# Second expert weights gathered from f32, the last sixth of wmod spread over the chunks, token rows gathered earlier

## The edit

- The second weights are no longer cast ahead into DRAM. The gathers of `w2` read the f32 input itself and cast on the way into SBUF, with indices 512 higher (`vidx`).
- The 48 casts left, those of `w1`, are issued four per chunk for chunks 2 to 13.
- The last sixth of wmod is loaded in eight pieces into the buffer `ez`, one a chunk; TensorE multiplies each piece in that chunk and VectorE sums them. Before, all eight were loaded after attention.
- Token rows are gathered five slots ahead instead of three.
- The loads of expert 7's weights, `first_w1(1)` and `first_w2(1)`, are placed elsewhere in GpSimd's order.

```diff
-    w2g_d = w2b_d.rearrange("(r c) n -> r (c n)", c=2)
+    w2g_d = w2_d.rearrange("(r c) n -> r (c n)", c=2)
...
-        mst3 = [at("mst3%d" % k, 1024, BF16, o_U + k * 2048)[0] for k in range(8)]
+        mst3, _ = at("mst3", 1024, BF16, o_ez)
...
                 def precast(n0, n1):
                     for n in range(n0, n1):
-                        m = 8 + n // 2
-                        src, dst = (w1_d, w1b_d) if n % 2 == 0 else (w2_d, w2b_d)
-                        g.dma_start(out=dst[(m - 8) * 128:(m - 7) * 128, :].rearrange("(a b) n -> b a n", b=16),
-                                    in_=src[m * 128:(m + 1) * 128, :].rearrange("(a b) n -> b a n", b=16)
+                        g.dma_start(out=w1b_d[n * 128:(n + 1) * 128, :].rearrange("(a b) n -> b a n", b=16),
+                                    in_=w1_d[1024 + n * 128:1152 + n * 128, :].rearrange("(a b) n -> b a n", b=16)
                                     ).then_inc(d_pre, 16)
...
-                precast(0, 5)
                 for i in range(1, 15):
                     O, Rr = i - 1, i - 2
                     residual(O, 0)
                     residual(O, 1)
-                    precast(5 + (i - 1) * 7, min(5 + i * 7, 2 * NPRE))
+                    if 3 <= i < 11:
+                        g.wait_ge(a_gl, 2 * (i + 1) + 2)
+                        g.dma_start(out=mst3, in_=wmod_d[(i - 3) * 128:(i - 2) * 128, 5120:6144]).then_inc(d_m3, 16)
+                    if 2 <= i < 14:
+                        precast(4 * (i - 2), 4 * (i - 1))
...
-                g.wait_ge(a_Sb, 8 * 15)
-                for k in range(8):
-                    g.dma_start(out=mst3[k],
-                                in_=wmod_d[k * 128:(k + 1) * 128, 5120:6144]).then_inc(d_m3, 16)
                 residual(14, 0)
...
-                        in_offset=bass.IndirectOffsetOnAxis(widx[:, c:c + 1], 0),
-                        bounds_check=weights_end, oob_is_err=False).then_inc(d_w2[QUEUE[s]][j], 16)
+                        in_offset=bass.IndirectOffsetOnAxis(vidx[:, c:c + 1], 0),
+                        bounds_check=w2_end, oob_is_err=False).then_inc(d_w2[QUEUE[s]][j], 16)
...
                 gather_rows(1)
                 gather_rows(2)
-                g.wait_ge(d_pre, 16 * 2 * NPRE)
+                gather_rows(3)
+                g.wait_ge(t_g, 64)
+                first_w1(1, (0, 1))
+                g.wait_ge(d_pre, 16 * NPRE)
                 for j in range(4):
                     g.wait_ge(t_w1, j + 1)
                     gather_w1(NEXT[0], j)
-                g.wait_ge(t_g, 64)
-                first_w1(1, (0, 1))
+                g.wait_ge(t_T2, 1)
+                g.wait_ge(v_meta, 1)
+                gather_rows(4)
                 g.wait_ge(d_yst, 16 * NCH)
                 g.wait_ge(d_dump, 64)
                 for s in range(NSLOT):
-                    if s + 3 < NSLOT:
-                        if s > 0:
-                            g.wait_ge(t_T2, s)
-                            g.wait_ge(v_meta, s)
-                        gather_rows(s + 3)
+                    if s + 5 < NSLOT:
+                        g.wait_ge(t_T2, s + 2)
+                        g.wait_ge(v_meta, s + 2)
+                        gather_rows(s + 5)
...
-                    if s == 0:
-                        first_w1(1, (2, 3))
                     if NEXT[s] is not None:
                         for j in range(4):
                             g.wait_ge(t_w2, 4 * s + j + 1)
                             gather_w2(NEXT[s], j)
-                    if s < 2:
-                        first_w2(1, (2 * s, 2 * s + 1))
+                    if s == 0:
+                        first_w1(1, (2, 3))
+                    if s == 1:
+                        first_w2(1)
...
+                def mod3_piece(k):
+                    pe.wait_ge(d_m3, 16 * (k + 1))
+                    for cc in range(8):
+                        mm = pe.matmul(R[1][:, 16 + cc:17 + cc], mst3[:, cc * 128:(cc + 1) * 128],
+                                       siluc[:, k:k + 1], start=True, stop=True)
+                    mm.then_inc(t_m3, 1)
...
-                pe.matmul(SA[:, 0:8], identb, zcols[:, 0:8], start=True, stop=False)
-                pe.wait_ge(d_m3, 128)
-                for k in range(8):
-                    for cc in range(8):
-                        mm = pe.matmul(SA[:, cc:cc + 1], mst3[k][:, cc * 128:(cc + 1) * 128],
-                                       siluc[:, k:k + 1], start=False, stop=(k == 7 and cc == 7))
-                mm.then_inc(t_m3, 1)
...
+                    if 3 <= i < 11:
+                        ve.wait_ge(t_m3, i - 2)
+                        if i == 3:
+                            chained(ve.tensor_copy(out=modc[:, 40:48], in_=R[1][:, 16:24]))
+                        else:
+                            chained(ve.tensor_tensor(out=modc[:, 40:48], in0=modc[:, 40:48],
+                                                     in1=R[1][:, 16:24], op=ALU.add))
```

More of the change, by code:

```diff
@@ L83, in build_program @@
     w1b_d = nc.dram_tensor("w1b", [6144, 2048], BF16).ap()
-    w2b_d = nc.dram_tensor("w2b", [6144, 2048], BF16).ap()
     rows_d = nc.dram_tensor("xrows", [NE * CAP, ROW // 2], I32).ap()
     w1g_d = w1b_d.rearrange("(r c) n -> r (c n)", c=2)
-    w2g_d = w2b_d.rearrange("(r c) n -> r (c n)", c=2)
+    w2g_d = w2_d.rearrange("(r c) n -> r (c n)", c=2)
     with contextlib.ExitStack() as st:
@@ L189, in build_program @@
         val, pad = tab("val", 40), tab("pad", 40)
-        gidx, widx = tab("gidx", 40, I32), tab("widx", 160, I32)
+        gidx, widx, vidx = tab("gidx", 40, I32), tab("widx", 160, I32), tab("vidx", 160, I32)
         gate, geq, sidx = tab("gate", 4), tab("geq", 4), tab("sidx", 4, I32)
@@ L454, in _ @@
                 weights_end = g.to_reg(3071)
+                w2_end = g.to_reg(4095)
                 def gather_rows(s):
@@ L795, in _ @@
                         rank(Rr)
+                    if 3 <= i < 11:
+                        mod3_piece(i - 3)
                 pe.wait_ge(v_qeT, 16)
@@ L981, in _ @@
                     if has(P):
+                        if 4 <= i < 12:
+                            act.wait_ge(t_m3, i - 3)
                         for hf in range(2):
@@ L1452, in _ @@
                                                 op0=ALU.mult, op1=ALU.add))
-                ve.tensor_tensor(out=v3(widx, 4), in0=b3(wof, 4), in1=b2(wbase, 40),
-                                 op=ALU.add).then_inc(v_tab, 1)
+                chained(ve.tensor_tensor(out=v3(widx, 4), in0=b3(wof, 4), in1=b2(wbase, 40),
+                                         op=ALU.add))
+                ve.tensor_single_scalar(out=vidx, in_=widx, scalar=512.0,
+                                        op=ALU.add).then_inc(v_tab, 1)
                 def slot_columns(s):
@@ L1478, in _ @@
                 slot_meta(0)
-                ve.wait_ge(t_m3, 1)
-                clamp(modc[:, 40:48], SA[:, 0:8])
+                clamp(modc[:, 40:48], modc[:, 40:48])
+                ve.wait_ge(a_Sb, 8 * (NCH - 1))
                 for k in range(8):
```

## The program it belongs to

```python
mod = (_silu(c) @ wmod).reshape(8, 6, 1, -1)
sa, ca, ga, sb, cb, gb = (mod[:, k] for k in range(6))     # ga, gb: abs at least 0.25
h = _layernorm(x) * (1 + ca) + sa
x = x + ga * gated_linear_attention(h)                     # 4 heads, chunked recurrence
h = _layernorm(x) * (1 + cb) + sb
probs = softmax(h @ router_w); top_v, top_i = top_k(probs, 2)
gate = top_v / sum(top_v)
for e in range(8):                                         # 1024 -> 2048 -> 1024
    out += gate[:, e] * (gelu(h @ w1[:, e]) @ w2[e])
x = x + gb * out
```

## Where the time went without the edit

| | before |
|---|---|
| time, median of 3 runs | 1460.34 us (1456.82 to 1535.72) |
| the profiled execution: time | 1472.65 us |
| its span, slowest core | 1471.1 us (the other cores 1428.0 to 1453.3) |
| TensorE busy (matmul) | 1256.9 us, 85% |
| VectorE, ScalarE, GpSimd busy | 664.4, 436.9, 563.4 us |
| DMA moved | 212.63 MB, 145 GB/s on average |

### One profiled run, no edit

How to read it: one execution, slowest core, us unless ns; L and a number is a source line. 1 busy time by engine, 2 the same in 40 slices (tenths; PEclk the granted TensorE clock), 3 DMA queues, 4 the chain that set the end, 5 groups by cost and what they waited for, 6 DMA issues and landing times.

```text
span 1471.1 us, 23593 instructions; the slowest of 8 cores (1428.0 to 1471.1 us)
## 1 busy us (share of the span) xinstructions
PE 1256.9 (85%) x7555; PEld 612.2 (42%) x7555; DVE 664.4 (45%) x1724; ACT 436.9 (30%) x865; POOL 563.4 (38%) x614
## 2 busy tenths in 40 slices
PE   1358899999999999999930988999999999999995
PEld 1114444444444444444410434444444444444442
DVE  0104556666767676666662322333332323332331
ACT  1114545555555555555400101111111111111110
POOL 5000131112222222221320546666666666666642
PEclk9967899999999999999965999999999999999999
DMA  9999989999999999999997697435874774364246
GB/s 170 173 176 168 184 116 132 135 128 131 130 124 136 136 134 135 135 129 124 149 183 142 102 164 228 106 57 163 255 175 103 214 241 97 44 218 94 48 119 183
DMA packets 84342, 212.63 MB, mean 145 GB/s; under 512 B 41437, under 2 KB 41821, under 8 KB 75008
## 3 DMA queue, kind: packets, MB, share of 16 engines
q0 software_dynamic: 78464, 192.86, 76.7%
q1 hardware_dynamic: 5760, 18.26, 4.1%
HBM read 522.74 MB, written 88.67 MB: 416 GB/s over the span
## 4 chain that ended last, share of the span: by engine, by line
PE 70%; DMA 9%; DVE 8%; issue 6%; POOL 2%; ACT 2%; another core or an unknown queue 1%; DVEq 1%; ACTq 0%; POOLq 0%
PE R L864 18%; PE R L605 17%; PE SA L890 8%; PE SB L890 8%; PE R L612 6%; PE T L579 4%; DMA wqk<-WqkT 3%; PE O L579 2%; DMA xrows<-rowl,posi 2%; DMA y<-yb,sidx 2%; DVE U L1116 1%; DVE sg L1123 1%; DMA rg<-xrows,gidx 1%; PE O L562 1%
## 5 line engine op out<-in xcount | busy, mean ns | idle before, releaser
L1069 ACT ACTIVATE he<-R 128x512 bf16<-128x512 f32 x156 | 90.6, 597 | 585.2 <-PE R L864 376.5
L422 POOL DMA_INDIRECT xrows<-row,posi x28 | 28.6, 1023 | 366.4 <-DVE posi L1238 329.7
L864 PE MATMUL R<-wqk,hT 128*128 128x512 bf16 x640 | 158.0, 388 | 10.8 <-issue 4.9
L1134 DVE TENSOR_SCALAR hT<-T,modc 128x128 bf16<-128x128 bf16 x440 | 115.9, 337 | 106.9 <-PE T L579 78.5
L864 PE MATMUL R<-wg,hT 128*128 128x512 bf16 x608 | 145.0, 379 | 4.8 <-issue 3.8
L605 PE MATMUL R<-wqk,hT 128*128 128x512 bf16 x512 | 121.8, 393 | 14.9 <-DMA wqk<-WqkT 14.9
L605 PE MATMUL R<-wv,hT 128*128 128x512 bf16 x512 | 120.6, 384 | 15.3 <-DMA wv<-WvT 14.8
L1503 DVE SCALAR_TENSOR_TENSOR yb<-SA,gate,gbc 128x512 f32<-128x512 f32 x39 | 29.3, 751 | 222.0 <-PE SB L890 138.8
L890 PE MATMUL SA<-wv,heT 128*128 128x512 bf16 x320 | 123.0, 385 | 6.6 <-DMA wv<-w2b,widx 5.0
L1496 DVE COPY heT<-O 128x1024 bf16<-128x1024 bf16 x78 | 53.1, 689 | 161.7 <-remote 118.3
L890 PE MATMUL SB<-wv,heT 128*128 128x512 bf16 x320 | 123.0, 384 | 1.9 <-issue 1.8
(11 more groups left out here) (233 smaller groups left out, 1933.8 us busy)
## 6 DMA issues: line engine op xcount, KB each, us to landing
w1b<-w1t POOLq DMA_DIRECT2D x48, 512.0 KB
w2b<-w2t POOLq DMA_DIRECT2D x48, 512.0 KB
xb<-x SPq DMA_DIRECT2D x16, 512.0 KB, 14.5
y<-xb SPq DMA_DIRECT2D x16, 512.0 KB, 13.5
wo<-wmod POOLq DMA_DIRECT2D x8, 768.0 KB, 73.0
wo<-wmod POOLq DMA_DIRECT2D x8, 512.0 KB, 19.6
wqk<-WqkT POOLq DMA_DIRECT2D x8, 512.0 KB, 40.6
wv<-WvT POOLq DMA_DIRECT2D x8, 512.0 KB, 60.9
```

The costliest lines, as they stand in the source:

```text
L422: g.indirect_dma_start(out=rows_d, out_offset=bass.IndirectOffsetOnAxis(posi[:, k:k + 1], 0), in_=(row[c % 3] if c < 14 else rowl[c - 14]) ...
L864: mm = pe.matmul(R[(4 * s + j) % 3], hT2[s % 2][:, k * 128:(k + 1) * 128], w1q[q][:, w0:w0 + 512], start=(k == 0), stop=(k == 7))
L1069: act.activation(out=he[s % 2][:, j * 512:(j + 1) * 512], in_=R[(4 * s + j) % 3], func=AF.Gelu).then_inc(a_he, 1)
L1134: mm = ve.tensor_scalar(out=dst[:, k * 128:(k + 1) * 128], in0=src[:, k * 128:(k + 1) * 128], scalar1=col(c_scale, k), scalar2=col(c_bias, ...
```

## Timing with the edit

Change in run time: +2.6%.

The changed kernel is slower: 1503.01 us median against 1465.58 us, 10 runs of each, ratio 1.0259 with a 95% interval of 1.0217 to 1.0301. In some executions of either kernel the cores of one die run at a lower clock; the ratio leaves these out, and since cores 2 and 3 were so disturbed in the profiled execution (1545.5 us, span 1544.0 us), the traces are read on cores 6 and 1, which were not. Of cores 0, 1 and 4 to 7, core 6 lost least: 19 us of span, where the median of the kernel lost 37 us.

What follows compares the result with a forecast made beforehand. TensorE was taken to bound attention and nearly the expert stage, with a queue-bound wait between. About minus 30 us from the turn, expert 7's loads and low clock, plus 8 us for f32 gathers, gave 1438 us, range 1414 to 1462.

Steps and rivals of the forecast that it cites:

- The turn: Between attention and experts: last row scatter lands near 780 instead of 801 us, minus 21 us; about minus 30 in sum.
- Expert 7's loads: Expert stage: reordering the loads of expert 7 should take away the 5.0 us wait for a second-weight gather.
- The length of the f32 transfer: Change of expert: 4.2 MB of second weights take 24 us from f32, against 14 us from bf16.
- Ten us more per change of expert mostly hide behind a slot of each queue: Expert stage: the longer f32 gather adds ten us per change of expert, mostly hidden behind a slot of each queue.
- plus 8 us: Expert stage: cost added for f32 gathers not fully hidden, given existing second-weight waits and the slowest core's last landing.
- The rival of the prediction: Expert stage: both queues change expert in neighbouring slots, last weights late, 20 us three times, 1490 us; chance of slower 0.05.

## Afterwards

### Why the prediction was wrong

The prediction was 1438 us, within a range of 1414 to 1462 us; the kernel became 2.6% slower. The main cause is that the second weights of an expert, read as f32, take 22 to 26 us instead of 13 us in GpSimd's one queue. With the gathers turned to a bf16 array and all else of the change kept, the kernel took 0.978 of the time of before (on another chip) instead of 1.026. The difference of the two ratios is 4.8% of the time before, about 70 us, lost by the f32 gathers on a gain of 2.2% by the rest. The changed kernel itself was not run on that chip; there the kernel before with the f32 gathers and only the casts of first weights took 1.032, and the changed kernel with GpSimd's old order 1.019.

- **The turn: right.** The prediction took 21 us from the earlier landing of the last row scatter, and some 30 us with the rest. The first expert slot started 28 us earlier on core 6 (806 to 778 us) and 21 us earlier on core 1. The last row scatters landed in 4.6 us instead of 34.5 us. The rest of the change without the f32 gathers gave 2.2%, about 32 us.
- **Expert 7's loads: half right.** A wait of 5.0 us for a second-weight gather should go, by another place of these loads in GpSimd's order; on core 6 it fell from 3.7 to 0.9 us. But the loads now stand ahead of an empty gather of first weights, which moves nothing, and TensorE waited 6.8 us for that one.
- **The length of the f32 transfer: right.** 24 us were forecast, 22 to 26 us measured. The Trainium skill, "DMA: Bandwidth & Descriptors", section "Where 436 GB/s comes from", gives about 358 GB/s of HBM for one core as the limit of a load. By that page 8.4 MB of f32 would take an estimated 23 us. The trace agrees with the time, 22 to 26 us, but not with the figure as a limit: gathers from bf16 moved 408 GB/s from 1270 to 1280 us on core 6. No run here tells the limit of the reads from the speed of the cast.
- **"Ten us more per change of expert mostly hide behind a slot of each queue", plus 8 us: this step failed.** It set the longer transfer against the slot of the other queue that lies between two uses of a buffer, and didn't ask when the transfer can start. Before, it started as the buffer came free: on core 6 the last of the four gathers of second weights was issued 0.8 us after that in nearly every slot. In the changed kernel it was issued 4.4 to 10.5 us after it at six of the seven changes of expert. The long transfer made GpSimd itself late: a scatter of output rows behind it in the queue landed only with its end (22 us after its issue at one change of expert), and GpSimd waits for that landing ahead of its next scatter, 91.0 us in seven times on core 6, up to 16.9 us. With the bf16 array it stood there once, for 16.3 us. It then catches up slowly, since the issues of one slot take it 13.6 us of a slot's 15.2 us. Late start and longer transfer together became waits: 28.8 us for second weights on core 6, against 2.8 us. At the two of these changes where the gathers came only 4.4 and 6.3 us late the longer transfer did hide, as was forecast. No run of the changed kernel's order issued the f32 gathers on time, so how much of the loss would go with that is open.
- **The clock was left out of that sum.** The 8 us had no term for matmuls at a lower clock. Behind the stops matmuls ran at the lower of the two clock levels, 1.2 GHz. The mean granted clock of the expert stage fell from 0.99 to 0.95 on core 6, and its 3428 matmuls were busy 16.5 us longer. This is a third of the 47 us by which the stage grew (622 to 669 us).
- **The rival of the prediction**, 1490 us, had both queues change expert in neighbouring slots and the weights of the last slot late, 20 us a time, three times over. The last slot was one of the places: one queue takes the last two slots in succession, and on core 6 TensorE stopped four times in the last product, 12.3 us in all (4.39, 3.05, 2.75, 2.07). The size was another: at three other changes of expert the stops of that queue summed to 4.7 to 6.0 us each, and the other queue stopped for 0.9 us in all.
- **What this account leaves open.** On core 1 the expert stage grew by 55 us. Waits for second weights grew by only 8.3 us there, while idle time of TensorE without any wait in the profile grew by 20.9 us. Whether that idle time comes from the f32 transfers isn't shown.

With half of the rows of each f32 gather left out, a transfer took 13 us again and the ratio was 0.978. So the length decides, not reading f32 as such. With GpSimd's old order put back, the ratio was 1.019 (1.0143 to 1.0245), still slower than before. TensorE then waited 50.0 us for token rows and 12.9 us for second weights in `wo` on core 6, all of it in the last slot; at the other changes of expert the gathers of second weights were issued at most 4.8 us after their buffer was free, and none of them stopped TensorE. The long transfer in an in-order queue delays what is next behind it, and of the two orders of issue tried here each only chose what that was.

### What to carry to other kernels

Before a transfer is made longer, read from the timeline the time between its actual issue and its first use, not the time between two uses of the buffer. Then ask what else stands behind it in the same queue and who waits for that: here the issuing engine itself waited for a scatter behind the long transfer, and the next gathers came up to 10.5 us late. Fewer bytes in all are no gain if the bytes that stay move to a place without slack: here 25 MB less were moved (212.63 to 187.46 MB, counted as written, so a gather from f32 counts as one from bf16), for some 10 us more at each change of expert, and the time got worse. To each new stop of TensorE add the matmuls that follow at the lower clock; here that was 16.5 us on 30.5 us of idle time.

### What the runs showed of the hardware

On core 1 of the changed kernel TensorE had stretches in which matmuls without a wait started 1.46 us apart, where 0.22 us is usual (start, us, matmul, idle before):

```profile
1110.71 0.38 PE L890 MATMUL SB<-wo,heT 128*128 128x512 bf16 x1
1111.26 0.38 PE L890 MATMUL SA<-wo,heT 128*128 128x512 bf16 x1 [0.16 <-issue]
1112.71 0.38 PE L890 MATMUL SB<-wo,heT 128*128 128x512 bf16 x1 [1.08 <-issue]
1114.17 0.38 PE L890 MATMUL SA<-wo,heT 128*128 128x512 bf16 x1 [1.08 <-issue]
```

Such idle time, put down to "issue", came to 40.6 us on core 1 after (16.7, 15.9, 4.2 and 3.8 us) and to 19.7 us before; on core 6 the waits list has none of it. On the other chip it goes with the core and not with the f32 transfers: core 1 had 0.2 us with the bf16 gathers and none with GpSimd's old order and f32, core 7 had 25.7 us with the bf16 gathers and 24.4 us with the old order and f32. What it is stays open.
